# A buffer for each of 20 expert-output gathers, and one semaphore per tile of tokens

## What was changed

`GATHER` gets 20 buffers in place of 4 and lies at the start of `XN`, over all of `XN` and `XK`, 40,960 bytes. GpSimd issues the 20 gathers without waiting for an add. There is one semaphore for each of the 10 tiles, which both of its gathers raise, and VectorE waits for 32 on it before the first of the tile's two adds.

```diff
-        GATHER = at("GATHER", [TP, 4, D], F32, "AT", 22272)
+        GATHER = at("GATHER", [TP, 2 * NT, D], F32, "XN")
...
-        gathered = [sem(f"gathered{n}") for n in range(4)]
+        gathered = [sem(f"gathered{n}") for n in range(NT)]
...
             for n in range(2 * NT):
-                if n >= 4:
-                    pool.wait_ge(half_added if n % 2 == 0 else y_ready, (n - 4) // 2 + 1)
-                g.indirect_dma_start(out=GATHER[:, n % 4, :], out_offset=None, in_=slots_out,
+                g.indirect_dma_start(out=GATHER[:, n, :], out_offset=None, in_=slots_out,
                                      in_offset=bass.IndirectOffsetOnAxis(ap=GIDX[:, n % 2, n // 2:n // 2 + 1], axis=0))\
-                 .then_inc(gathered[n % 4], 16)
+                 .then_inc(gathered[n // 2], 16)
...
             for i in range(NT):
+                dve.wait_ge(gathered[i], 32)
                 for c in range(2):
                     n = 2 * i + c
-                    dve.wait_ge(gathered[n % 4], 16 * (n // 4 + 1))
                     if c:
                         dve.wait_ge(half_added, i + 1)
-                    v.scalar_tensor_tensor(X[:, i, :], GATHER[:, n % 4, :], K[2 + c][:, i:i + 1], X[:, i, :], ALU.mult, ALU.add)\
+                    v.scalar_tensor_tensor(X[:, i, :], GATHER[:, n, :], K[2 + c][:, i:i + 1], X[:, i, :], ALU.mult, ALU.add)\
                      .then_inc(y_ready if c else half_added, 1)
```

## What the kernel has to compute

```python
raw_gates = softmax(einsum('bnd,de->bne', x, w_gating))
gate_1, index_1 = max(raw_gates), argmax(raw_gates)          # the same for the second choice
gate_1, gate_2 = gate_1 / denom, gate_2 / denom
pos1 = cumsum_exclusive(mask_1) * mask_1                     # the token's place in its expert
mask_1 = mask_1 * (pos1 < capacity)
...
expert_inputs = einsum('bnd,bnec->ebcd', x, dispatch)
hidden = relu(einsum('ebcd,edh->ebch', expert_inputs, w1))
expert_outputs = einsum('ebch,ehd->ebcd', hidden, w2)
output = einsum('ebcd,bnec->bnd', expert_outputs, combine)   # added to the residual
```

## Where the time went without the edit

| | |
|---|---|
| median of 3 runs | 1447.54 us (1444.25 to 1447.76) |
| span of the profiled execution | 1444.7 us |
| TensorE matmul busy | 1071.2 us (74%) |
| VectorE busy | 784.6 us (54%) |
| ScalarE busy | 471.2 us (33%) |
| GpSimd busy | 417.0 us (29%) |
| last expert output evacuated, starts | 1387.00 us |
| first gather starts | 1393.30 us |
| last add starts | 1439.58 us |

### Profiler output for the unedited kernel

The page is one execution under the profiler, slowest core; times in us unless marked ns, Lnnn a source line. Parts: engine busy times, 40 slices in busy tenths (PEclk is TensorE's granted clock), DMA queues, the critical chain, the costliest instruction groups (busy, mean ns, idle before and its releaser), DMA issues.

```text
span 1444.7 us, 18526 instructions
## 1 busy us (share of the span) xinstructions
PE 1071.2 (74%) x5660; PEld 657.1 (45%) x5660; DVE 784.6 (54%) x1284; ACT 471.2 (33%) x717; POOL 417.0 (29%) x249
## 2 busy tenths in 40 slices
PE   1978766666658886599999979999879712887830
PEld 1545633333334453245555645555576511555520
DVE  4395489999983366255541254130545551566633
ACT  1434056666651202154430032123212101444510
POOL 2462044343440000244420064130000243243433
PEclk9998968888778998799999989999989755899975
DMA  4300000000002000821110001010000026677545
GB/s 133 107 30 22 23 0 1 1 0 1 1 1 87 22 0 0 305 66 44 47 56 5 0 1 59 30 59 0 29 1 1 30 74 165 176 216 227 178 113 154
DMA packets 62154, 89.01 MB, mean 62 GB/s; under 512 B 9905, under 2 KB 30005, under 8 KB 61967
## 3 DMA queue, kind: packets, MB, share of 16 engines
q1 hardware_dynamic: 53132, 77.92, 17.3%
q0 software_dynamic: 8960, 10.29, 2.7%
HBM read 56.90 MB, written 31.25 MB: 61 GB/s over the span
## 4 chain that ended last, share of the span: by engine, by line
PE 53%; DVE 16%; issue 13%; ACT 7%; DMA 5%; POOL 3%; DVEq 1%; ACTq 0%; SPq 0%; POOLq 0%
PE PS L954 33%; PE PS L1105 6%; PE PS L1078 5%; DVE ONEHOT_S L1504 3%; DMA GATHER<-slots_out,GIDX 2%; PE PS L1235 2%; PE PS L1128 2%; POOL slots_in L641 2%; DMA STG<-in_L_mix_WkT_dram 2%; DVE XET L1802 1%; ACT AWAY L767 1%; ACT W L900 1%; ACT ONEHOT_S L770 1%; DVE QW L1402 1%; ACT XET L913 1%
## 5 line engine op out<-in xcount | busy, mean ns | idle before, releaser
L1078 PE MATMUL PS<-ONEHOT_S,ONEHOT_D 128*128 128x314 f16 x720 | 150.9, 369 | 87.1 <-DVE ONEHOT_S L1504 70.4
L954 PE MATMUL PS<-XT,GU 128*128 128x416 f16 (+1 forms) x792 | 145.6, 343 | 13.9 <-POOL WD L592 13.9
L1078 PEld LDWEIGHTS PS<-ONEHOT_S,ONEHOT_D 128*128 128x128 f16 x720 | 75.6, 116 | 161.1 <-issue 65.8
L954 PE MATMUL PS<-W,XT 128*125 128x512 f16 x600 | 138.9, 392 | 7.7 <-DVE XN L1568 4.7
L1504 DVE TENSOR_SCALAR ONEHOT_S<-IOTA_S,SRC,SRCV 128x626 f16<-128x626 f16 x280 | 140.4, 561 | 0.2 <-PE PS L1078 0.2
L954 PEld LDWEIGHTS PS<-XT,GU 128*128 128x128 f16 x792 | 77.7, 98 | 86.8 <-issue 28.4
L954 PEld LDWEIGHTS PS<-W,XT 128*125 (+1 forms) x600 | 84.7, 142 | 60.7 <-issue 16.7
L571 POOL TENSOR_TENSOR ACCI<-ACCI,LH 125x1256 int32<-125x1256 int32 x20 | 64.6, 3228 | 135.1 <-DVE LH L1488 135.1
L630 POOL TENSOR_TENSOR W<-STG,W 128x2048 f16<-128x2048 f32 x16 | 65.3, 4083 | 113.9 <-ACT W L900 113.9
L586 POOL TENSOR_TENSOR QUANT<-TERN,QUANT 128x1536 f32<-128x1536 f16 x11 | 34.4, 3125 | 209.3 <-DVE TERN L1557 209.3
L1105 PE MATMUL PS<-AT,XK 125*128 125x416 f16 (+1 forms) x480 | 87.2, 344 | 4.2 <-issue 4.2
(11 more groups left out here) (270 smaller groups left out, 1753.6 us busy)
## 6 DMA issues: line engine op xcount, KB each, us to landing
STG<-in_L_ffn_w_dram SPq DMA_DIRECT2D x32, 512.0 KB, 4.6
slots_in<-ZERO SPq DMA_DIRECT2D x1, 9984.0 KB, 29.8
XE<-slots_in SPq DMA_DIRECT2D x16, 624.0 KB
slots_out<-EO SPq DMA_DIRECT2D x16, 624.0 KB
STG<-in_L_mix_w_qkv_dram SPq DMA_DIRECT2D x3, 1024.0 KB, 5.2
counts_low_kept<-AT SPq DMA_DIRECT2D x1, 3051.8 KB
STG<-in_L_ffn_w_gateT_dram SPq DMA_DIRECT2D x11, 256.0 KB, 3.0
STG<-in_L_ffn_w_upT_dram SPq DMA_DIRECT2D x11, 256.0 KB, 3.4
```

The costliest lines, as they stand in the source:

```text
L954: last = te.matmul(dst, a, b, start=(n == 0), stop=(n == len(pairs) - 1))
L1078: last = te.matmul(PS[:, ds((before + i) % 2 * 2 + (4 + h), 1), 0:HW].rearrange("p a c -> p (a c)"), ONEHOT_D[:, j // BATCH, j % BATCH, :] ...
```

## A guess before measuring

GpSimd, waiting for buffers, was taken to set the pace in the last 51 us. Gains and costs of 9.9 - 1 - 0.8 = about 8 us gave 1439.7 us, range 1436.0 to 1443.5.

## On the chip

About level: a run takes 0.45% less time than it did.

The changed kernel takes 1440.03 us (median of 7 runs, 1438.93 to 1441.95) against 1447.54 us before (7 runs, 1444.25 to 1450.56): ratio 0.9955, 95% interval 0.9941 to 0.9969, so 4.5 to 8.5 us faster. Its profiled execution has a span of 1438.0 us, against 1444.7 us.

What follows compares the result with a forecast made beforehand.

Steps and rivals of the forecast that it cites:

- the 8 us of its sum: Last 51 us: 9.9 us from an earlier last gather, less 1 for adds and 0.8 for landing, about 8 us.
- Nineteen steps of 1.51 us: Gathers at the end: without buffer waits the last starts at 1422.0 instead of 1431.9 us, 9.9 us earlier.
- Two adds behind the last landing: Last tile: the common semaphore puts both adds behind the last landing, costing one add and its wait, about 1 us.
- The last gather lands after 8.5 us: End of the gathers: denser traffic, 255 GB/s with DMA engines some 0.89 busy, makes landing 8.5 us against 7.7.
- The rest of the end: After the last add: the stretch from 1439.6 to 1444.7 us stays as it was.
- The strongest way to the other side: Last gathers: landings set the limit, all 12.1 us return as landing time, about 1449 us; slower given 0.03.

## Looking back

### Why the prediction was right

**The main cause.** The time fell because GpSimd no longer waits for an add to release one of four buffers before it issues the next gather. Those waits were 12.1 us in 11 places in the last 51 us of the kernel, where no matmul runs and gathers, adds and output stores are all that is left. Without them the last gather started 30.1 and 30.6 us after the first in two traces, in place of 38.6. Two runs isolate the waits. Both kept the 20 buffers in their new place and had a semaphore for each gather, and only the waits differed: with them the kernel took 1445.72 us, a ratio to the kernel before of 0.9991 (0.9979 to 1.0004), and the waits were 12.5 us again; without them it took 1439.33 us, a ratio of 0.9963 (0.9950 to 0.9977). So the place and the number of the buffers are worth nothing by themselves.

**The time.** 1439.7 us was forecast, and 1440.03 (ratio 0.9955, 0.9941 to 0.9969) and, in a second comparison, 1439.43 us (0.9946, 0.9929 to 0.9964) were measured. The forecast's way was right, and the 8 us of its sum are nearly met by the medians, which fell by 7.5 and 7.4 us. They are met less well by the traces: from the first gather to the end of the span, here called the tail, the two of the changed kernel are 4.9 and 7.1 us shorter than that of before. Term by term, forecast and then the two traces: the last gather earlier by 9.9, 8.4 and 8.0 us; two adds behind it, 1, 0.8 and 0.8 us back; its landing later by 0.8, 1.0 and -0.3 us; the end longer by 0, 1.7 and 0.4 us. The mechanism is as forecast, but that the median came within 0.3 us is in part luck: the median of the kernel before was itself 1447.54, 1444.67 and 1446.82 us in three comparisons. The first gather started anywhere from 1387.0 to 1394.1 us in eight traces whose programs are the same up to there, so a single pair of spans proves little. Two tails with GpSimd's waits (51.4 us before, 51.7 with the waits put back beside a semaphore for each gather) and the two of the changed kernel differ by 6.2 us on average; the 1.2 us between that and the medians lies within the intervals and isn't explained further.

**Step by step.**

- *Nineteen steps of 1.51 us bring the last gather forward by 9.9 us.* Right in its mechanism, 1.5 to 1.9 us too large: it came 8.4 and 8.0 us earlier. Of the 9.9 us the waits, less the gaps that take their place, make 12.1 - 11 x 0.30 = 8.8; another 0.9 were two gathers that occupied GpSimd for 1.65 and 1.70 us in place of 1.21, and such gathers did not go. In the first trace five of the 20 took 1.35 to 1.59 us, which adds 1.25 us, in the second five took 1.42 to 1.60, which adds 1.7. In the first trace all five started while VectorE ran a pair of adds; two more that did took 1.24 and 1.21 us. In all eight traces no gather that started outside an add took more than 1.26 us. The steps of the 20 scatters of tokens, on which the pace rested, had no adds of this size beside them, and VectorE ran nothing beside the last 13; the longest scatter, 1.80 us, started while VectorE scaled a tile of 128 x 2048. That the adds make the gathers longer was not tried by itself. The Trainium skill, page SBUF — State Buffer, section on two separate sides, says that a VectorE operation with two SBUF inputs and a GpSimd operation that reads SBUF take a shared port pair in turn; the adds have two such inputs, and the five long gathers agree with it, the two of 1.24 and 1.21 us do not show it, and no run here isolates it.
- *Two adds behind the last landing cost about 1 us.* They are there, 0.8 us in both traces, as the gap between the two adds is 0.03 us and not the 0.30 that was taken. With a semaphore for each gather that 0.8 us went, but the kernel took 1439.33 us (ratio 0.9963, 0.9950 to 0.9977), so the whole time doesn't show it.
- *The last gather lands after 8.5 us, since gathers and stores together make traffic of 255 GB/s with the DMA engines 0.89 busy.* The landing measured 8.7 and 7.4 us, the traffic 218 and 221 GB/s at 0.74 and 0.71 in two stretches with gathers. The sum of bytes is not what counts most. With nine of ten output stores left out the gathers came as densely and the last landed after 5.4 us, none after more than 6.6; with all ten stores, the same bytes, each issued as 112 and 13 partitions, the last landed after 7.0 us and none after more than that, where it was 10.7 and 8.9 at most. So it is the stores that lengthen the landings, and the way they are issued has a large part in it.
- *The rest of the end, from the last add on, stays at 5.1 us.* It was 6.8 and 5.5 us, so a term that was put at nothing measured 1.7 and 0.4 us. In the first trace three stores followed one another closely at the end. A store of 125 partitions takes 5.1 us there when it is the only one, with nine of ten left out, so what it had to wait for is the smaller part. While only stores were under way the share of busy DMA engines lay flat at 0.32 to 0.33 with 121 GB/s, about five of 16 engines. With each 125-partition store issued as 112 and 13 partitions that stretch went, the end took 3.5 us, the tail fell from 46.5 and 44.3 to 40.9 us, and the kernel took 1434.81 us (ratio 0.9932, 0.9909 to 0.9955).
- *The strongest way to the other side, that landings and not issue set the pace so that 12.1 us of waits return as landing time.* It did not come about: the pace of the gathers was GpSimd's, with 0.30 us between one and the next, and the longest landings grew, to 10.7 and 8.9 us from 8.0, by far less than 12.1 us.

The Trainium skill, page DMA: Bandwidth & Descriptors, section "Why a DMA increments its semaphore by 16 and not by 1", says that a transfer takes the largest number of engines up to 16 that divides its outer dimension, so 5 for 125 partitions, 16 for 112 and 13 for 13. The flat 0.33 agrees with that, and so does the share of 0.84 at 256 GB/s while the last tile's stores of 112 and 13 partitions were alone under way. Which engines are busy no view of the profile tells.

### What to carry to other kernels

Where an issuing engine waits for a buffer in a stretch in which it sets the pace, count its unhindered steps (here 1.21 + 0.30 us) and compare with the distance it keeps: the difference is the most that more buffers can give (9.9 us here, of which 8.4 and 8.0 came), and regions whose data is dead by then are a free place for them. Before counting it as won, look at what the quicker engine will meet: here the output stores, which, at 125 partitions each, lengthened the gathers' landings and left two thirds of the DMA engines' time idle once they were alone. And merge two completions into one semaphore only where nobody waits for the buffers behind it.

### What the runs showed of the hardware that was not expected

- While only stores of 125 partitions of 2 KB are under way the share of busy DMA engines stays at 0.33 with 121 GB/s; a lone one showed 0.31 with 91. Issued as 112 and 13 partitions the same rows showed 0.84 with 256 GB/s and took the end of the kernel, from the last add on, from 6.8 and 5.5 us (5.1 for a lone store) to 3.5, and the longest landing of the gathers beside them from 10.7 and 8.9 us to 7.0.
- One semaphore for two gathers is without visible effect when the buffers are 20 (1439.33 us with one each, 1440.03 and 1439.43 with one for two), but cost 5.5 us between the first gather and the end with GpSimd's waits kept as for a ring of four (57.2 us against 51.7), as it lets no buffer go until both gathers of a pair have landed.
- The same instructions ahead of the first gather took from 1387.0 to 1394.1 us in eight executions, as much as the whole effect of the change.
